# q and k written in another order, p kept in key order, and the dilated V of a unit all on chip

### What does this kernel compute?

```python
def _forward(x, qk_w, v_w):
    ...
    qk = jnp.einsum('bchw,oc->bohw', x, qk_w)
    v = jax.nn.relu(jnp.einsum('bchw,oc->bohw', x, v_w))

    def part_r(t):
        b, c = t.shape[:2]
        return t.reshape(b, c, WS, n1, WS, n2).transpose(0, 3, 5, 1, 2, 4).reshape(b * n1 * n2, c, WS, WS)
    ...
    def part_c(t):
        b, c = t.shape[:2]
        return t.reshape(b, c, n1, WS, n2, WS).transpose(0, 2, 4, 1, 3, 5).reshape(b * n1 * n2, c, WS, WS)
    ...
    def win_attn(qk_win, v_win):
        ...
        attn = jax.nn.softmax(jnp.einsum('bhnd,bhmd->bhnm', q, k) * SCALE, axis=-1)
        o = jnp.einsum('bhnm,bhmd->bhnd', attn, vv)
        return o.transpose(0, 1, 3, 2).reshape(bw, HEADS * dhv, WS, WS)
    o_remote = merge_r(win_attn(part_r(qk), part_r(v)), B)
    o_close = merge_c(win_attn(part_c(qk), part_c(v)), B)
    out = o_remote + o_close
    return out[:, :, :H, :W]
...
x = x + _L0_conv_ref(_gn(x), L0_conv_qk_w, L0_conv_v_w)
```

### What does the change do?

The high and low parts of q and k are read from PSUM and stored in another loop order: the innermost step of the store is now 2 elements of 16 bits (4 bytes) and was 14 (28 bytes). For q this turns the order of the read from PSUM instead. k is stored row by row of the image's strip, and `tokens` and `relay` take it from there. The two parts of p are stored in the order in which the exponentials lie, in close steps too (the innermost step was 7 elements there). `vd` holds 8 rows and not 4, and the 8 rows are gathered in one go. In each engine's `step` some calls change places, the relay is spread as 2, 3, 2 and 1 rows over the close steps and not 2, 2, 2, 2, and the second `mix` of a step runs in the step after.

```diff
@@ -103,7 +103,7 @@
         qd = sb("qd", [P, 2, NW, GROUP, 2], F16)
 
         vc = sb("vc", [P, NW, NW // 2, 2, P], F16)
-        vd = sb("vd", [P, 4, NW // 2, 2, P], F16)
+        vd = sb("vd", [P, NW, NW // 2, 2, P], F16)
 
         w_f = sb("w_f", [P, TILES, 768], F32)
         w_hi = sb("w_hi", [P, TILES, 768], F16)
@@ -156,7 +156,7 @@
 
         s_load = [sem(f"s_load{n}") for n in range(4)]
         s_out = [sem(f"s_out{n}") for n in range(4)]
-        s_in = [sem(f"s_in{n}") for n in range(4)]
+        s_in = [sem(f"s_in{n}") for n in range(NW)]
         s_move = sem("s_move")
         s_res = [sem(f"s_res{t}") for t in range(TILES)]
         s_store = [sem(f"s_store{t}") for t in range(TILES)]
@@ -227,16 +227,25 @@
             NORM[4 + k // 2 if k < 8 else k].append(k)
         EARLY = {8 + k: [k] for k in range(8)}
         LATE = {0: [8, 9, 10], 1: [11, 12, 13], 2: [14, 15]}
+        RELAY = {0: (0, 1), 1: (2, 3, 4), 2: (5, 6), 3: (7,)}
         DEVIATION = 3
 
         def tokens(qk, dil, row, w, h, part):
 
             a = (qd if dil else qc)[DH * h:DH * h + DH, qk, row, :, :]
+            if qk and not dil:
+                return view(a, 2 * WS * w + part, [[2 * SIDE, WS], [2, WS]])
             return view(a, 2 * TOK * w + part, [[2, TOK]])
 
         def pixels(qk, row, part):
 
-            return view(qc[:, qk, row, :, :], part, [[2 * TOK, NW], [2, WS], [2 * WS, WS]])
+            order = [[2 * WS, NW], [2 * SIDE, WS], [2, WS]] if qk else [[2 * TOK, NW], [2 * WS, WS], [2, WS]]
+            return view(qc[:, qk, row, :, :], part, order)
+
+        def projected_row(qk, bank):
+
+            order = [[TOK, NW], [WS, WS], [1, WS]] if qk else [[TOK, NW], [1, WS], [WS, WS]]
+            return view(ps_j[:, bank, :], 0, order)
 
         def by_row(a):
             return a.rearrange("p (w a b) -> p w a b", w=NW, b=WS)
@@ -244,13 +253,9 @@
         def by_window(a):
             return a.rearrange("p (w t) -> p w t", t=TOK)
 
-        def by_key(a):
-            return a.rearrange("p (w a b) -> p w a b", a=WS, b=WS)
-
         def keyed(e, part):
 
-            order = [[WS, WS], [1, WS]] if attended(e)[1] else [[1, WS], [WS, WS]]
-            return view(pr[:, e % 2, part, :, :], 0, [[SLOT, 2 * NW], *order])
+            return view(pr[:, e % 2, part, :, :], 0, [[SLOT, 2 * NW], [1, TOK]])
 
         def slotted(a, offset):
             return view(a, offset, [[SLOT, NW], [1, TOK]])
@@ -313,7 +318,7 @@
                 for s in s_out:
                     reached(s, at.unit(unit, 64, 64))
                 for s in s_in:
-                    reached(s, at.unit(unit - 2, 64, 64))
+                    reached(s, at.unit(unit - 2, 32, 32))
                 for w in range(NW):
                     for carry, lo, hi in ((0, 0, WS - w), (1, WS - w, WS)):
                         if lo == hi:
@@ -329,13 +334,8 @@
             def gather(at, e):
 
                 unit, dil, rows = attended(e)
-                n = (e % HALF - HALF // 2) // 2
-                if n == 0:
-                    reached(s_move, at.unit(e // HALF, 16 * MOVES, 16 * MOVES))
-                reached(s_mix, at.row(e - (2 if n else 6), 1))
                 for rr in range(2):
-                    slot = 2 * (e % 2) + rr
-                    reached(s_in[slot], at.unit(e // HALF, 64, 32 * n))
+                    slot = rows[rr]
                     for odd in range(2):
                         b = v_dil[unit:unit + 1, :]
                         i = bass.AP(b.tensor, b.offset + 2 * P * (odd * DILATED + WS * rows[rr]),
@@ -364,12 +364,10 @@
                 if e % HALF == 3 and at.attends(e):
                     move(at, e // HALF)
                 if e % HALF == 4 and at.attends(e):
-                    gather(at, e)
-                    gather(at, e + 1)
-                if e % HALF == 7 and at.attends(e):
-                    gather(at, e - 1)
-                if e % HALF == 0 and at.attends(e - 1):
-                    gather(at, e - 1)
+                    reached(s_move, at.unit(e // HALF, 16 * MOVES, 16 * MOVES))
+                    reached(s_mix, at.row(e - 5, 1))
+                    for j in range(HALF // 2):
+                        gather(at, e + j)
                 if e == 2 and at.attends(-1):
                     residual_out(at, -1, at.it - 1, 1)
                 if e == 4 and at.attends(-1):
@@ -399,7 +397,6 @@
                 step(last, e, images - 1)
             for e in range(STEPS):
                 step(final, e, None)
-            gather(final, STEPS - 1)
             residual_out(final, STEPS - 1, images - 1, 1)
             for t in range(TILES):
                 reached(s_store[t], 16 * images)
@@ -493,9 +490,8 @@
                 if rr == 0:
                     need(pe, s_add, at.step(e - 1))
                 if dil:
-                    n = (e % HALF - HALF // 2) // 2
-                    pe.wait_ge(s_in[2 * (e % 2) + rr], at.unit(e // HALF, 64, 32 * n + 32))
-                    values = vd[:, 2 * (e % 2) + rr, :, :, :]
+                    pe.wait_ge(s_in[rows[rr]], at.unit(e // HALF, 32, 32))
+                    values = vd[:, rows[rr], :, :, :]
                 else:
                     pe.wait_ge(s_vlo, at.proj(HALF * (e // HALF) + rows[rr] + 3 - HALF))
                     values = vc[:, rows[rr], :, :, :]
@@ -516,6 +512,8 @@
                     scores(at, e)
                 if at.projects(e):
                     project_q(at, e)
+                if at.attends(e - 3):
+                    mix(at, e - 3, 1)
                 if at.attends(e - 2):
                     turn(at, e - 2, 0)
                 if at.projects(e):
@@ -530,8 +528,6 @@
                     project_v(at, e)
                 if e == DEVIATION and at.ahead:
                     variance(at, 1)
-                if at.attends(e - 2):
-                    mix(at, e - 2, 1)
 
             pe.wait_ge(s_const, 32)
             pe.wait_ge(s_zero, ZEROS)
@@ -565,12 +561,12 @@
                 act.wait_ge(s_q, at.proj(e))
                 need(act, s_rel, at.moved(unit, r))
                 need(act, s_scores, at.step(HALF * unit + r // 2))
-                copy(pixels(0, r, 0), by_row(ps_j[:, (3 * e) % 2, 0:GROUP])).then_inc(s_qhi, 1)
+                copy(pixels(0, r, 0), projected_row(0, (3 * e) % 2)).then_inc(s_qhi, 1)
 
             def k_part(at, e):
                 unit, r = before(e)
                 act.wait_ge(s_k, at.proj(e))
-                copy(pixels(1, r, 0), by_row(ps_j[:, (3 * e + 1) % 2, 0:GROUP])).then_inc(s_khi, 1)
+                copy(pixels(1, r, 0), projected_row(1, (3 * e + 1) % 2)).then_inc(s_khi, 1)
 
             def v_part(at, e):
                 unit, r = before(e)
@@ -591,7 +587,7 @@
 
                 act.wait_ge(s_norm, at.step(e))
                 need(act, s_turn, at.row(e - 2, 1))
-                copy(keyed(e, 0), by_key(ex[:, e % E_BUFFERS, :])).then_inc(s_phi, 1)
+                copy(keyed(e, 0), by_window(ex[:, e % E_BUFFERS, :])).then_inc(s_phi, 1)
 
             def turned(at, e, rr):
                 act.wait_ge(s_turn, at.row(e, rr))
@@ -605,24 +601,21 @@
 
             def step(at, e):
                 chunks = NORM[e % STEPS] if at.ahead and e < STEPS else []
-                if at.attends(e - 1):
-                    p_part(at, e - 1)
                 if at.projects(e):
                     q_part(at, e)
                 if at.attends(e - 2):
                     turned(at, e - 2, 0)
+                if at.attends(e - 1):
+                    p_part(at, e - 1)
                 if at.attends(e):
                     exp(at, e)
-                for k in chunks[:1]:
-                    x_part(at, k)
                 if at.projects(e):
                     k_part(at, e)
+                    v_part(at, e)
                 if at.attends(e - 2):
                     turned(at, e - 2, 1)
-                for k in chunks[1:]:
+                for k in chunks:
                     x_part(at, k)
-                if at.projects(e):
-                    v_part(at, e)
 
             act.dma_start(w_f[:, :, 0:512], qk_wt.rearrange("(t p) n -> p t n", p=P)).then_inc(s_w, 16)
             act.dma_start(w_f[:, :, 512:768], v_wt.rearrange("(t p) n -> p t n", p=P)).then_inc(s_w, 16)
@@ -645,18 +638,17 @@
         def _(dve):
             V = nc.vector
 
-            def low(o, bank, hi):
-                return V.tensor_tensor(o, by_row(ps_j[:, bank, 0:GROUP]), hi, ALU.subtract)
+            def low(at, e, qk):
+                unit, r = projected(e)
+                return V.tensor_tensor(pixels(qk, r, 1), projected_row(qk, (3 * e + qk) % 2), pixels(qk, r, 0), ALU.subtract)
 
             def q_part(at, e):
-                unit, r = projected(e)
                 dve.wait_ge(s_qhi, at.proj(e))
-                low(pixels(0, r, 1), (3 * e) % 2, pixels(0, r, 0)).then_inc(s_qlo, 1)
+                low(at, e, 0).then_inc(s_qlo, 1)
 
             def k_part(at, e):
-                unit, r = projected(e)
```

(41 more changed lines are left out.)

### What did one profiled run look like?

One profiled execution on the slowest core, in us unless ns is written; L12 is line 12 of the kernel. 1 busy time (PEld: TensorE's weight loads), 2 busy tenths in 40 slices (PEclk: granted clock), 3 DMA queues, 4 the chain that ended last, 5 costly groups with the idle time before them and its releaser, 6 DMA issues.

```text
span 6808.1 us, 287426 instructions
## 1 busy us (share of the span) xinstructions
PE 4386.4 (64%) x125056; PEld 3395.1 (50%) x125056; DVE 4564.5 (67%) x5880; ACT 4472.0 (66%) x4097; POOL 3349.3 (49%) x3400
## 2 busy tenths in 40 slices
PE   4666666666666666666666666666666666666666
PEld 3554545444544545455454454545554544555454
DVE  6666666666666666666666666666666666666665
ACT  4766666666666666666666666666666666666665
POOL 3545445455454544545544545444454454544544
PEclk8778787877777887788777788777787787787887
DMA  3233232332323323323233232232332323323232
GB/s 94 87 101 102 83 98 89 95 105 85 96 89 93 105 85 99 99 81 105 88 95 101 85 101 91 90 102 84 103 99 79 102 88 98 105 85 96 88 93 90
DMA packets 725485, 639.16 MB, mean 94 GB/s; under 512 B 37680, under 2 KB 707632, under 8 KB 707888
## 3 DMA queue, kind: packets, MB, share of 16 engines
q1 hardware_dynamic: 723312, 619.72, 29.5%
q10 hardware_dynamic: 960, 0.90, 0.0%
HBM read 414.95 MB, written 308.28 MB: 106 GB/s over the span
## 4 chain that ended last, share of the span: by engine, by line
issue 38%; ACT 29%; DVE 13%; POOL 13%; PE 7%; ACTq 1%; DMA 0%; POOLq 0%; DVEq 0%; SPq 0%
ACT qc L556 23%; POOL ex L832 9%; DVE sums L707 5%; DVE xt L720 4%; ACT pt L556 2%; DVE qc L649 2%; POOL qd L855 2%; POOL xn_lo L826 2%; PE ps_s L475 2%; PE ps_o L510 1%; ACT xn_hi L556 1%; DVE rsum L712 1%; PE ps_j L416 1%; ACT ex L603 1%; PE ps_j L418 1%
## 5 line engine op out<-in xcount | busy, mean ns | idle before, releaser
L649 DVE TENSOR_TENSOR qc<-ps_j,qc 128x392 f16<-128x392 f32 x1024 | 1913.2, 1868 | 1828.5 <-ACT qc L556 1828.5
L556 ACT ACTIVATE qc<-ps_j 128x392 f16<-128x392 f32 x1024 | 1946.5, 1901 | 201.2 <-PE ps_j L418 200.6
L556 ACT ACTIVATE pr<-ex 128x784 f16<-128x784 f32 x512 | 1062.0, 2074 | 1344.9 <-POOL ex L832 1340.1
L838 POOL TENSOR_TENSOR pr<-ex,pr 128x784 f16<-128x784 f32 x512 | 1264.8, 2470 | 1092.1 <-ACT pr L556 1092.1
L832 POOL TENSOR_TENSOR ex<-ex,rsum 128x784 f32<-128x784 f32 x512 | 769.7, 1503 | 1147.8 <-DVE rsum L712 1142.5
L556 ACT ACTIVATE pt<-ps_t 128x784 f16<-128x784 f32 x1024 | 1156.1, 1129 | 19.1 <-PE ps_t L488 19.1
L416 PE MATMUL ps_j<-w_hi,xn_hi 128*128 128x128 f16 x4096 | 1065.6, 277 | 34.7 <-DVE qc L649 33.3
L417 PE MATMUL ps_j<-w_lo,xn_hi 128*128 128x128 f16 x4096 | 1062.4, 277 | 0.0
L418 PE MATMUL ps_j<-w_hi,xn_lo 128*128 128x128 f16 x4096 | 1057.1, 276 | 0.0
L826 POOL TENSOR_TENSOR xn_lo<-xt,xn_hi 128x392 f16<-128x392 f32 x512 | 466.2, 912 | 1170.2 <-ACT xn_hi L556 1170.2
L510 PE MATMUL ps_o<-pt,vd 49*64 49x49 f16 x24576 | 482.8, 248 | 767.4 <-ACT pt L556 753.4
(11 more groups left out here) (52 smaller groups left out, 6890.5 us busy)
## 6 DMA issues: line engine op xcount, KB each, us to landing
xin<-x_dram SPq DMA_DIRECT2D x527, 196.0 KB, 2.5
res<-x_dram SPq DMA_DIRECT2D x64, 1568.0 KB, 8.8
v_close<-vc SPq DMA_DIRECT2D x1024, 98.0 KB
vd<-v_dil SPq DMA_DIRECT2D x1024, 98.0 KB
out_dram<-res SPq DMA_DIRECT2D x64, 1568.0 KB, 5.6
v_dil<-v_close SPq DMA_DIRECT2D x128, 196.0 KB
v_dil<-v_close SPq DMA_DIRECT2D x128, 168.0 KB
v_dil<-v_close SPq DMA_DIRECT2D x128, 140.0 KB
```

Of the source, the lines that this page charges most:

```text
L556: return nc.scalar.activation(o, i, ACT.Copy)
L649: return V.tensor_tensor(o, by_row(ps_j[:, bank, 0:GROUP]), hi, ALU.subtract)
L838: G.tensor_tensor(out=keyed(e, 1), in0=by_key(ex[:, e % E_BUFFERS, :]), in1=keyed(e, 0), op=ALU.subtract).then_inc(s_plo, 1)
```

### What were the times without the change?

| what | before |
|---|---|
| median of three runs | 6,818.1 us |
| profiled execution, its own time | 6,809.87 us |
| span of its profile | 6,808.1 us |
| VectorE (DVE) busy | 4,564.5 us (67%) |
| ScalarE (ACT) busy | 4,472.0 us (66%) |
| TensorE (PE) busy | 4,386.4 us (64%) |
| GpSimd (POOL) busy | 3,349.3 us (49%) |
| granted TensorE clock, mean | 0.795 of 2.4 GHz |
| DMA queue of the kernel's own transfers (q1) | 29.5% of 16 engines |

### What was predicted before the run?

A ring of waits bounds the kernel at 13.3 us a step; 6.4 us less gives 6.9, below TensorE's 8.6, so TensorE sets 9.1 us a step: 4,660 us plus about 45 for start and end, 4,700 us, range 4,300 to 5,250.

### What happened to the run time?

Faster: a run takes 27.7% less time than it did.

The changed kernel takes 4,932.8 us (median of four runs, 4,921.06 to 4,936.39) against 6,816.5 us of the kernel before in the same comparison: a ratio of 0.7233, with a 95% interval of 0.7220 to 0.7247. The forecast was 4,700 us, with a range of 4,300 to 5,250.

The account below looks back on a forecast made before the run.

Parts of the forecast that it names:

- ring of waits: Around each of the 512 steps, 13.3 us; holds the q and k writes; shorter stores remove 5.2 us, p copy 1.2.
- The size of the stores: Four writes of q and k, 1.87 to 1.90 us each at 28-byte pitch, taken at 0.6 us at 4 bytes.
- The copy of p: ScalarE's p copy in close steps, 3.25 us at 14-byte pitch against 0.88 in order: 2.4 us less in half the steps.
- Both rivals: Slow PSUM reads for q, about 5,200 us, one chance in five; small strides being what costs, 6,950 us, slower 0.03.
- a q that keeps its 1.9 us: Milder rival: q's 28-byte PSUM read costs as much as the old store; about 5,200 us, one chance in five.
- The way to a slower kernel: Small strides cost, k and q stay at 1.9 us, three-row relay delays p: 6,950 us; chance of slower 0.03.
- What sets the end: TensorE, busy 8.6 us a step at a clock near 0.8, sets the end: 9.1 us a step expected.
- the clock would rise only a little: TensorE's granted clock, near 0.8, may rise a little with fewer gaps; its work stays 8.6 us a step.
- holes: TensorE idle time left by the ring, each image's turn and GpSimd's uneven relay, within the 9.1 us a step.
- three-row relay: GpSimd's relay in the new order delays p by about 0.5 us a step; part of the 6,950 us slower case.
- V all on chip: Dilated V kept on chip moves no more bytes and TensorE hardly waits for it: given nothing.
- VectorE: Busiest engine before at 67%; its busy time falls by 1,300 us to about 3,264 us, 6.4 us a step.

### Why was the prediction right, and where it was not?

- **The cause of the gain: right, and shown.** The prediction put the gain on the stores: q and k written at 28-byte steps and p at 14-byte steps were links of a ring of waits around every step. That is the main cause of the measured time. With the stores alone as the change has them, and the old order of the calls, the kernel took 5,106 us against 6,807: 1,701 us less, or 90% of the change's 1,884. The new traversal of q and k alone gave 1,296 us, p in key order alone 307 us.
- **The size of the stores: right for q and p, somewhat short for k.** The prediction took 0.6 us for each write of q and k. ScalarE measured 0.61 us for q and 0.78 for k (695 ns on average, 1,901 before), VectorE 678 ns on average (1,868 before). With k written as q is, in its old place, ScalarE's mean for q and k together was 606 ns; the rest came with k's row-by-row place. The copy of p takes 0.87 us in all steps, as assumed; it had been 3.25 us in close ones. The Trainium skill, "SBUF — State Buffer" (Door 1), says that two accesses or more have to fall into one 16-byte line for full speed; the trace agrees: 392 elements took 1.9 us at 28-byte steps and 0.6 us at 4-byte steps, and VectorE's addition of the result, which stores at 8-byte steps in dilated steps and mostly at 4-byte steps in close ones, took 0.62 us in both, before and after.
- **Both rivals fell.** The prediction gave one chance in five to a q that keeps its 1.9 us because PSUM is now read at 28-byte steps. With both q and k read like that the copies took 606 and 600 ns; against the 541 ns of ScalarE's copy in order from SBUF that leaves 0.07 us for the read and the 4-byte step together. For TensorE such a step was not free: score matmuls that read k from SBUF at 28-byte steps took 269 ns against 196 each, 354 us more in all. The way to a slower kernel, small steps being what costs, fell with the same copies. (Its 6,950 us fits 0.5 us more in each of the 256 close steps; in all 512 steps it would be 7,064.)
- **What sets the end: right, in two terms that were both off.** The prediction said that TensorE would set it, and its share of the chain of waits went from 7% to 55%. That share is a rough guide: in the kernel with p's copy put back, which is as fast, it is 36%. Firmer is the sum: of 4,934 us TensorE was busy for 3,803, and for another 788 it sat in gaps of over 0.3 us in which the profile shows no wait for another engine. The prediction left its work at 8.6 us a step, because the clock would rise only a little, and gave 0.5 us a step for holes, 9.1 us. Measured, it is 3,803 / 512 = 7.4 us busy and 1,131 / 512 = 2.2 us idle, 9.6 us. One term failed because the busy time was carried over at the old clock: the clock rose from 0.795 to 0.925 as the idle stretches went, and 583 us of the gain are TensorE's busy time getting shorter. The holes, on the other side, are four times what was allowed. Too much by 1.2 us and too little by 1.7 us a step nearly cancel, so it is in part luck that 4,700 us came within 5% of the measured 4,933.
- **The holes.** Of TensorE's gaps of over 0.3 us, 437 us lie between runs of matmuls (261 us of that are waits for another engine, 176 us are not), and 612 us inside runs, where no semaphore is waited for (317 us before). Such a gap is seen at the turn of an image, and also in the middle of the 96 score matmuls. That they come from two runs of small matmuls side by side was my theory, and it fell: with the second mix back beside the scores they were 614 us. The traces show what they go with. In the kernel after, 98% of the 464 gaps inside runs end 1.20 to 1.65 us after a 16 KB packet of the queue that the profile names `instruction` has landed, where of moments taken at random 10% do; 388 of the 464 return at 14 places of the program of an image. In every other run of this case it is 96% or more of such gaps. So TensorE most likely waited there for its next instructions. No run changed how they are supplied, so what this costs in the end is not shown. The sum moves with the rest of the kernel: 100 us with the old stores and the new order, where TensorE waits for VectorE instead, and 757 us with the new stores, the old order and V's eight rows.
- **The order of the calls: missed.** The prediction gave the new order nothing, and feared 0.5 us a step from the three-row relay. With all stores as slow as before, the new order alone took the kernel from 6,803 to 5,943 us; on top of the new stores (and V's eight rows) it takes the ratio from 0.7526 to 0.7233, 3.9% or about 200 us. Without it the kernel would still lie inside the predicted range. Which of its moves brings this is only in part shown. The moves of ScalarE and TensorE belong together: with the second mix alone put back at the end of its step the kernel took 5,601 us, 668 more, because TensorE then waited 692 us (8 us otherwise) for a copy that ScalarE now makes behind that of V. The place of p's copy, which I took for the reason after seeing a 1,340 us wait vanish in front of it, does nothing by itself: put back, 4,927 us. The moves of VectorE and GpSimd and the spread of the relay were not tried alone.
- **V all on chip: right.** It was given nothing, and with the new stores and the old order it made 5,106 into 5,124 us, a difference at the edge of what the runs resolve.
- **VectorE.** The prediction had 3,264 us busy and it is 3,711. The scaling of x grew from 575 to 1,067 ns, as it now runs beside GpSimd's half of p. It costs no time that the runs resolve: with p's copy put back at the head of ScalarE's step it is 587 ns again, and the kernel is as fast (4,927 us).

### What carries over to other kernels?

Look at the inner step of every 16-bit store before moving any call: a copy at 14- or 28-byte steps took three to four times as long as the same copy at 4-byte steps or in order, and a copy that lies in the ring of waits holds every engine of the ring; turn the loop so that the odd stride falls on ScalarE's or VectorE's read from PSUM, and check what a new place does to TensorE's reads. When stores and order are changed together, expect their gains to overlap (1,701 and 860 us alone, 1,884 together), and move calls of two engines as a pair: half of such a move can cost more than the whole gives (668 us against about 200). When a change removes TensorE's idle time, price its own work at the higher clock too, and leave room for gaps that no semaphore explains: those of the trace of before are too low a price (317 us, then 612), since other waits cover some of them.

### What did the runs show that I had not expected?

- A mean duration can mislead about cost. ScalarE's copy of the transposed p is the same in all kernels, and took 1,129 ns before, 821 ns after, and 946 ns with the old stores and the new order. It looks slower behind a slow store, but the added time is overlap: before, its record starts on average 0.48 us before the end of the slow store in front of it, and it ends 0.65 us behind that store. In the kernel after, behind the copy of V, the overlap is 0.10 us and it ends 0.71 us behind. These rows show no cost of the slow store to its successor. Two neighbours in the timeline of the kernel before:

```profile
3001.77 1.82 ACT L556 ACTIVATE qc<-ps_j 128x392 f16<-128x392 f32 x1
3003.12 1.12 ACT L556 ACTIVATE pt<-ps_t 128x784 f16<-128x784 f32 x1
```

- VectorE's scaling of x, float to float in SBUF, takes 0.47 us when GpSimd does nothing and 1.5 us on average when it meets GpSimd's subtraction of p (268 of 512 times in the kernel after); where that one began first, it ends 0.22 us after it. Two such pairs from the timeline of the kernel after, by engine:

```profile
2009.83 1.50 DVE L712 TENSOR_SCALAR xt<-xin,norm 128x392 f32<-128x392 f32 x1
...
2019.62 1.50 DVE L712 TENSOR_SCALAR xt<-xin,norm 128x392 f32<-128x392 f32 x1
```

```profile
2009.48 1.63 POOL L830 TENSOR_TENSOR pr<-ex,pr 128x784 f16<-128x784 f32 x1 [2.75 <-ACT pr L552]
...
2019.26 1.63 POOL L830 TENSOR_TENSOR pr<-ex,pr 128x784 f16<-128x784 f32 x1 [3.38 <-ACT pr L552]
```

  The Trainium skill, "SBUF — State Buffer" ("SBUF: two separate sides"), describes a port pair that GpSimd and some VectorE instructions hold in turn for a whole instruction; these two pairs agree with it.
- Long gaps cost TensorE twice. In the turn of an image in the kernel after, TensorE stood still for 3.11 and 2.48 us, and from 2,040.4 to 2,043.4 us the granted clock was 0.50, its lower level: projections that issue 0.17 us apart at the upper level are 0.33 us apart. Not every gap does this: 1 us after their ends the clock was low behind 47 of the 54 gaps of over 3 us, and behind 138 of the 229 of over 1.5 us.

```profile
2037.21 0.81 PE L472 MATMUL ps_s<-qc 64*49 64x49 f16 x71 [3.11 <-issue]
2040.49 0.47 PE L472 MATMUL ps_s<-qc 64*49 64x49 f16 x25 [2.48 <-issue]
...
2041.52 0.53 PE L415 MATMUL ps_j<-xn_hi,w_lo 128*128 128x392 f16 x1
2041.85 0.53 PE L413 MATMUL ps_j<-xn_hi,w_hi 128*128 128x392 f16 x1
...
2045.25 0.33 PE L413 MATMUL ps_j<-xn_hi,w_hi 128*128 128x392 f16 x1
2045.42 0.33 PE L414 MATMUL ps_j<-xn_lo,w_hi 128*128 128x392 f16 x1
```
